# Mixing the routed expert results of image 0 from step 14, four steps for five results, in place of step 17 and three for four

### Which function is being tuned?

```python
dqx, dqw = _fake_quant(x, weight)          # amax per channel over all 32 images
x = conv3x3(dqx, dqw) + bias               # (32, 64, 56, 56)

t = tokens(group_norm(x, gn_scale, gn_bias))           # (T, 64)
topw, topi = top_k(softmax(t @ Wg), 2)
topw = topw / sum(topw)
gates = zeros((T, 8)).at[arange(T)[:, None], topi].set(topw)
g = einsum('tc,eci->tei', t, w1) + b1
u = einsum('tc,eci->tei', t, w3) + b3
ye = einsum('tei,eic->tec', silu(g) * u, w2) + b2      # 128 hidden channels
routed = einsum('tec,te->tc', ye, gates)
shared = silu(t @ sw1 + sb1) * (t @ sw3 + sb3) @ sw2 + sb2
out = x + (routed + shared)
```

### What was edited?

```diff
-FIRST_MIX = 17
+FIRST_MIX = 14
@@
     if p == 0:
-        return max(k + LAG + 1, FIRST_MIX + (k - TILES) * 3 // 4)
+        return max(k + LAG + 1, FIRST_MIX + (k - TILES) * 4 // 5)
```

### What did one profiled run look like?

The page is one execution under the profiler, slowest core; times in us unless marked ns, Lnnn a source line. Parts: engine busy times, 40 slices in busy tenths (PEclk is TensorE's granted clock), DMA queues, the critical chain, the costliest instruction groups (busy, mean ns, idle before and its releaser), DMA issues.

```text
span 441.8 us, 11613 instructions; the slowest of 8 cores (440.1 to 441.8 us)
## 1 busy us (share of the span) xinstructions
PE 352.7 (80%) x3848; PEld 191.5 (43%) x3848; DVE 313.0 (71%) x398; ACT 207.1 (47%) x295; POOL 194.4 (44%) x210
## 2 busy tenths in 40 slices
PE   0000000799999999999999999999999999999995
PEld 0000000698554447544445674444445544444441
DVE  1687767862696668578858827876798778777777
ACT  1000000064567864676665435665565554556551
POOL 7000430000011476688846616553466764376662
PEclk9999999999999999999999999999999999999999
DMA  8999999932006499254456402831343273145200
GB/s 233 319 322 333 328 324 328 265 107 91 2 2 126 86 263 214 60 130 112 118 116 169 121 1 53 189 102 38 92 126 79 48 184 111 41 126 130 56 21 19
DMA packets 19161, 61.70 MB, mean 140 GB/s; under 512 B 3104, under 2 KB 5664, under 8 KB 18976
## 3 DMA queue, kind: packets, MB, share of 16 engines
q1 hardware_dynamic: 18672, 59.02, 48.2%
q10 hardware_dynamic: 432, 1.94, 1.6%
HBM read 54.93 MB, written 3.61 MB: 132 GB/s over the span
## 4 chain that ended last, share of the span: by engine, by line
PE 74%; DMA 14%; DVE 6%; issue 4%; POOL 0%; ACT 0%; SPq 0%; DVEq 0%; ACTq 0%; POOLq 0%
PE slot L1255 40%; PE ye L1263 19%; DMA amring<-in_x 14%; PE slot L1105 8%; DVE amall L814 3%; PE ye L1222 2%; PE slot L1172 1%; DVE h L1013 1%; PE slot L1183 1%; PE slot L1193 1%; DVE prod L1037 0%; ACT s L749 0%; DVE prod L1054 0%; PE ye L1209 0%; DVE acc L1048 0%
## 5 line engine op out<-in xcount | busy, mean ns | idle before, releaser
L1255 PE MATMUL slot<-tok,mstage 64*64 64x392 f32 x2304 | 288.9, 491 | 0.9 <-DVE h L1013 0.9
L1263 PE MATMUL ye<-h,w_sb 64*64 64x392 f32 x1136 | 210.4, 489 | 0.1
L1013 DVE SCALAR_TENSOR_TENSOR h<-slot,packed,s 128x784 f32<-128x784 f32 x144 | 148.7, 1032 | 53.4 <-PE slot L1255 43.3
L749 ACT ACTIVATE s<-slot,packed 128x784 f32<-128x784 f32 x144 | 131.8, 915 | 100.2 <-PE slot L1255 99.8
L1255 PEld LDWEIGHTS slot<-tok,mstage 64*64 64x64 f32 x2304 | 125.0, 132 | 94.8 <-issue 80.3
L1263 PEld LDWEIGHTS ye<-h,w_sb 64*64 64x64 f32 x1136 | 80.5, 133 | 49.9 <-issue 41.3
L584 POOL TENSOR_TENSOR pprod<-yes,amring 128x392 f32<-128x392 f32 x62 | 64.1, 1034 | 44.0 <-ACT yes L759 43.7
L602 POOL TENSOR_TENSOR acc<-acc,pprod 128x392 f32<-128x392 f32 x62 | 64.1, 1034 | 12.7 <-POOL pprod L584 11.2
L814 DVE TENSOR_REDUCE amall<-amring 128x1 f32<-128x1568 f32 x28 | 50.0, 1785 | 18.6 <-DMA amring<-in_x 18.5
L602 POOL TENSOR_TENSOR acc<-acc,prod 128x392 f32<-128x392 f32 x39 | 40.1, 1028 | 48.7 <-DVE prod L1054 32.5
L1037 DVE SCALAR_TENSOR_TENSOR prod<-ye,packed,amring 128x392 f32<-128x392 f32 x49 | 30.6, 625 | 29.9 <-PE ye L1263 29.7
(11 more groups left out here) (112 smaller groups left out, 201.5 us busy)
## 6 DMA issues: line engine op xcount, KB each, us to landing
amring<-gates_d SPq DMA_DIRECT2D x128, 196.0 KB, 4.1
amring<-in_x SPq DMA_DIRECT2D x29, 784.0 KB, 7.8
out<-acc SPq DMA_DIRECT2D x16, 196.0 KB, 3.9
xin<-in_x SPq DMA_DIRECT2D x3, 784.0 KB, 7.8
q_oth<-q_own SPq DMA_DIRECT2D x6, 391.5 KB, 5.4
amring<-in_x SPq DMA_DIRECT2D x3, 392.0 KB, 6.8
mstage<-in_w ACTq DMA_DIRECT2D x1, 1152.0 KB, 7.9
packed<-in_consts ACTq DMA_DIRECT2D x1, 456.0 KB, 7.6
```

The costliest lines, as they stand in the source:

```text
L749: act.activation(s_sb[kk % 2][:], g_slot(kk)[:, :, 0:TN], ACT.Silu, bias=b13_sb[:, expert_of(k), 0:1]).then_inc(s_done, 1)
L1013: dve.scalar_tensor_tensor(h_sb[kk % H_RING][:], u_slot(kk)[:, :, 0:TN], b13_sb[:, expert_of(k), 1:2], s_sb[kk % 2][:], ALU.add, ALU.mult) ...
L1255: ins = pe.matmul(out[half, a, 0:TN], mstage[rows, expert_of(k), w, half], tok[p % 2][rows, t * TN:(t + 1) * TN], start=True, stop=True)
L1263: ins = pe.matmul(down_bank(kk)[a * C:(a + 1) * C, 0:TN], w2_sb[rows, expert_of(kk % STEPS), :], h_sb[kk % H_RING][rows, a, :], start=(r = ...
```

### How long did it take before?

| | before |
|---|---|
| time, median of 3 | 443.54 us |
| profiled execution: its own time | 443.45 us |
| profiled execution: span of the slowest core | 441.8 us |
| spans of the 8 cores | 440.1 to 441.8 us |
| TensorE matmul busy | 352.7 us (80%) |
| VectorE busy | 313.0 us (71%) |
| ScalarE busy | 207.1 us (47%) |
| GpSimd busy | 194.4 us (44%) |
| chain that ended last | PE 74%, DMA 14%, DVE 6%, issue 4% |

### What was predicted before the run?

TensorE was taken to bound the kernel where the change acts. One new wait, 1.3 us by the chain and taken as 1.2, with nothing counted back, gave 444.7 us, between 443.9 and 445.4; slower by over 0.2% with chance 0.63.

### Faster or slower?

Change in run time: +0.33%.

| | before | after |
|---|---|---|
| time, median of 7 | 443.73 us | 445.07 us |
| profiled execution: its own time | 443.45 us | 444.97 us |
| its span, slowest core | 441.8 us | 443.4 us |
| spans of the 8 cores | 440.1 to 441.8 | 441.6 to 443.4 |
| VectorE busy | 313.0 us | 312.9 us |

The ratio of the times is 1.0033, with a 95% interval of 1.002 to 1.0046: the change made the kernel slower, by 0.9 to 2.0 us.

A forecast was written before the change was run, and what follows sets the result against it.

The forecast's parts named there:

- a new wait of TensorE for image 1's gate rows: At step 30, TensorE's row products wait for gate values queued on GpSimd behind k = 21; 1.2 us.
- The sum: From h of step 27 at 181.44 to image 1's gate rows at 186.49, 1.3 us after 185.18; taken as 1.2.
- the time isn't won back: After the wait at step 30, TensorE has no other work to put there, so the 1.2 us stay.
- mixing earlier takes nothing from TensorE: Mixing earlier on VectorE or GpSimd takes no product from TensorE; mixing instructions stay the same in number and size.
- The small stretch at the change of images: Steps 38 to 40: late products stretched a w2 group by a few tenths (0.52 us); nothing counted back.
- strongest way to end on the other side: GpSimd's smaller backlog at the change of images shortens products and waits by a microsecond, paying for the wait; 443.6 us.

### Why was the prediction right?

The time before was 443.73 us and after 445.07 us, ratio 1.0033 with an interval of 1.002 to 1.0046; forecast were 444.7 us, within 443.9 to 445.4, and a slower kernel, by a new wait of TensorE for image 1's gate rows.

**The main cause.** TensorE waits 1.3 us, once, at the start of step 30, for the gate values of image 1, which GpSimd makes in its queue order. Before the change they stood behind result k = 18; after it they stand behind k = 21, whose addition needs a product that VectorE can only make behind the hidden values h of step 27, and step 27 comes behind a convolution of 9.05 us. With all mixing left as early as in the change and the three gate instructions moved ahead of that one addition, the distance on TensorE from the convolution to the gate rows was 15.2 us again in place of 16.4, and the kernel took 0.9997 times the time of the kernel before (interval 0.9981 to 1.0012).

**The sum.** The forecast added the links of the chain from h of step 27 to the gate rows by durations of before and came to a delay of 1.3 us, taken as 1.2 for overlaps. Measured on all 8 cores: 16.40 to 16.41 us less 15.18 to 15.22, that is 1.2 us. The overlaps are small and lie between neighbours: the product starts 0.95 us after h does (182.02 to 182.97), while h is 1.03 long, and the first gate instruction 0.98 us after the addition (183.73 to 184.71), which was counted with 1.01. The Trainium skill, page "PSUM — Partial Sum Buffer", section "Engine vs sequencer instructions", calls the queues of ScalarE, VectorE and GpSimd strictly first in, first out, and says that TensorE's matmuls start in program order. The trace agrees: GpSimd stood idle 1.03 us before the addition of k = 21 with the gate instructions, whose last input VectorE had finished at 178.64 us, right behind it, and TensorE stood 1.3 us with the products of step 30 behind the gate rows.

**That it isn't given back.** The forecast said that the time isn't won back, since TensorE sets the pace. From image 1's gate rows to the end of the span TensorE took 256.3 to 256.6 us before and 256.2 to 256.6 after. Putting a wait of 3.6 us at the same place in the kernel before, by moving the three gate instructions behind a later addition and nothing else, raised the time from 445.44 to 449.76 us (one execution each). Behind that wait nothing was caught up either: from the gate rows to the end took 257.0 us on the one core whose clock stayed full, and 258.0 to 259.5 us on the seven whose granted clock fell.

**What was not to cost.** The forecast said that mixing earlier takes nothing from TensorE. With the start at step 14 alone, at the old rate, the distance from the convolution to image 1's gate rows stayed at 15.2 us and one execution took 445.24 us beside 445.44 for the kernel before; from image 0's gate rows to the convolution the change itself left 38.92 to 39.15 us (before 38.93 to 39.08). The new rate alone, with the old start, brought the wait of 1.3 us and the distance of 16.4 us. So of the two parts the rate carries the wait; no usable time was measured for the rate alone. The forecast may be a little too clean here: with a start at step 14 the stretch up to the convolution took more than 39.0 us on 8 of 26 cores, up to 39.71, and with a start at step 17 on 1 of 22, up to 39.08, with pauses of TensorE of 0.3 and 0.6 us on two of the long ones. Their cause is open. With the gate instructions moved ahead of the one addition, the earlier mixing cost at most 0.12% of the time, the upper end of the interval given with the main cause.

**The small stretch at the change of images.** Before the change four w2 products took 0.52 us there in place of 0.33, beside VectorE's late mixing products; the forecast counted nothing back from this. After, such a group took 0.48 us, at 210.22, with VectorE's last product (1.17 us) and image 1's first shared result again side by side at step 38. The forecast's strongest way to end on the other side was that a smaller backlog of GpSimd would pay for the wait by about a microsecond; it brought nothing that can be seen, as the stretch behind the gate rows is as long as before.

**What was a little off.** The time is 0.4 us above the forecast of 444.7 us: the difference is 1.34 us in place of 1.2, and the kernel before came out at 443.73 us over 7 runs in place of 443.54 over 3. What every core's trace shows is 1.2 us; the rest is within the interval of the ratio and has no cause shown.

### What carries over to other kernels?

An engine without steps of its own runs its queue in the order in which the schedule wrote it; a schedule constant that moves large work can move small urgent work behind an instruction that waits for another engine. After changing such a constant, list what now stands ahead of each result that the bounding engine waits for, and above all whether it depends on a product of a step behind a long block (here a 9 us convolution). Here one place in a queue of 210 instructions was the whole loss that every core showed; moving the three gate instructions one addition forward brought the time back to that of the kernel before, but not below it: the traces show no wait of TensorE that earlier mixing shortened.

### What did the runs show of the hardware?

- TensorE standing still 3.6 us was followed by a fall of the granted clock on seven of eight cores: with gate values behind a later addition in the kernel before, its mean from 190 to 195 us was 0.50 to 0.67 on these (0.66 on core 1) against 1.00 on core 3 of the same execution, and on core 1 ten products took 2.15 us in place of 1.14. Behind the 1.3 us of the change the clock stayed at 1.00 on all eight cores; windows of the kernel after, core 1:

```profile
180.00:190.00 10.00, 8.72 (x108) 4.17 (x104) 5.72 (x7) 6.10 (x10) 8.27 (x10) 1.00 0.18 49
190.00:200.00 10.00, 9.88 (x122) 4.54 (x114) 8.14 (x11) 7.20 (x13) 8.47 (x9) 1.00 0.75 177
```

  The Trainium skill, page "TensorE: Matmul & The Clock Gate", section "What's actually happening", says that TensorE's clock is throttled by default and that activity releases it, at one of two rates. The trace agrees as to the rates: on core 1 with the wait of 3.6 us the granted clock was 1.00 up to 189.80 us and 0.50, which is the lower level of 1.2 GHz, from 191.20 to 193.36 us, while the ten products ran.

- VectorE's product with both inputs in SBUF took 0.56 us beside an idle GpSimd and 1.27 us in the line below, beside a busy one (the longest of the 16 took 1.37 us). Timeline of VectorE, kernel after, core 1 (the undelayed one, at 182.97, is shown with the result):

```profile
186.92 1.27 DVE L1040 TENSOR_TENSOR prod<-yes,amring 128x392 f32<-128x392 f32 x1
```

  The Trainium skill, page "SBUF — State Buffer", section "SBUF: two separate sides", says that a VectorE instruction with two SBUF inputs and a GpSimd instruction that reads SBUF take a shared pair of ports in turn, each for its whole length. The trace agrees with turns: at 186.92 GpSimd was in an instruction of 1.01 us that had begun at 186.75, and the product ended at 188.19, 0.43 us after it.
